# Moving small pieces of work between three busy engines in a kernel with a recurrence

## The edit

Weights: step 0 of the quantising (a reduction), steps 1 and 2 (small), 3 and 6 (elementwise) move from the end of a step's sums to places behind the spread of h or ahead of it. Tokens: the fourth of four parts is scaled and rounded by VectorE. Steps 5, 6 and 7: four direct pairs and four staged tiles in place of three and six; the fourth pair is written by TensorE right behind the third, and reduced inside tanh. ScalarE sums ten rows of h in steps 5 to 7 and nine in step 8, in place of eight. In the tail 11 repeats in place of 14.

```diff
@@ -87,15 +87,16 @@
         GATE_STEPS = (PEAK_STEP, PEAK_STEP + 1, PEAK_STEP + 2)
         magnitudes_at = (range(0, 4, 2), range(4, EARLY_MAGNITUDES, 2))
         TOKEN_PARTS = 4
+        SCALAR_TOKEN_PARTS = 3
         SIDE_BANKS = 2
         half_step = -(-PLAIN_PER_STEP // 2)
         plain_chunks = [(a, min(b, T)) for t in range(PLAIN_STEPS) for a, b in (
             (PLAIN_PER_STEP * t, PLAIN_PER_STEP * t + half_step),
             (PLAIN_PER_STEP * t + half_step, PLAIN_PER_STEP * (t + 1)))]
 
-        DIRECT_PAIRS = {FIRST_TILE_STEP: 1, FIRST_TILE_STEP + 1: 3, FIRST_TILE_STEP + 2: 3, FIRST_TILE_STEP + 3: 3, PEAK_STEP: 2}
-        STAGED_TILES = {t: 6 for t in range(FIRST_TILE_STEP, PEAK_STEP)}
-        STAGED_SLOTS = {5: (0, 1), 6: (2,), 7: (3,), 8: (4, 5)}
+        DIRECT_PAIRS = {FIRST_TILE_STEP: 1, FIRST_TILE_STEP + 1: 4, FIRST_TILE_STEP + 2: 4, FIRST_TILE_STEP + 3: 4, PEAK_STEP: 2}
+        STAGED_TILES = {t: 6 if t == FIRST_TILE_STEP else 4 for t in range(FIRST_TILE_STEP, PEAK_STEP)}
+        STAGED_SLOTS = {6: {5: (0, 1), 6: (2,), 7: (3,), 8: (4, 5)}, 4: {6: (0,), 7: (1,), 8: (2, 3)}}
         PAIRS = sum(DIRECT_PAIRS.values()) + sum(STAGED_TILES.values()) // 2
 
         def direct_before(t):
@@ -304,7 +305,7 @@
         X_BANKS = 2
         HALVES = ((0, 1), (2, 3))
 
-        SCALAR_H_ROWS = {1: 1, 2: 4, 3: 2, 4: 2, 5: 8, 6: 8, 7: 8, 8: 8}
+        SCALAR_H_ROWS = {1: 1, 2: 4, 3: 2, 4: 2, 5: 10, 6: 10, 7: 10, 8: 9}
         SCAN_X_EARLY = range(FIRST_TILE_STEP + 1, PEAK_STEP + 1)
         POOL_NEGATES_H = range(FIRST_TILE_STEP + 1, PEAK_STEP + 1)
         VECTOR_ROWS = {0: OWN // 2, 9: 3, 10: 2}
@@ -536,8 +537,8 @@
                 elif t in GATE_STEPS:
                     for n in gates_in_slot(t, slot):
                         gate_tile(n)
-                elif slot in STAGED_SLOTS:
-                    for i in STAGED_SLOTS[slot]:
+                elif t in STAGED_TILES:
+                    for i in STAGED_SLOTS[STAGED_TILES[t]].get(slot, ()):
                         tile_for_scalar(t, i)
 
             pe.wait_ge(ones_set, 1)
@@ -603,6 +604,8 @@
                         if n == 0 and g == half[0]:
                             if DIRECT_PAIRS.get(t, 0) > 2:
                                 pair_for_vector(t, 2)
+                            if DIRECT_PAIRS.get(t, 0) > 3:
+                                pair_for_vector(t, 3)
                             keep_clock(t, 1)
                     if n == 0:
                         if t == PEAK_STEP:
@@ -661,8 +664,11 @@
             def fold_h_rows(u):
 
                 act.wait_ge(low_copied[H], G * (u + 1))
+                first = OWN - SCALAR_H_ROWS[u]
                 act.wait_ge(h_negated[1], u + 1)
-                for n in range(OWN - SCALAR_H_ROWS[u], OWN):
+                for n in (*range(max(first, OWN // 2), OWN), *range(first, OWN // 2)):
+                    if n == first and n < OWN // 2:
+                        act.wait_ge(h_negated[0], u + 1)
                     row = links[H][:, n, 0:CHAIN - 1]
                     nc.scalar.activation(row, row, ACT.Copy, accum_out=h_sums[:, n:n + 1]).then_inc(h_rows_summed, 1)
 
@@ -685,7 +691,7 @@
             def bias_tokens():
 
                 act.wait_ge(hs_scaled, 1)
-                for i in range(TOKEN_PARTS):
+                for i in range(SCALAR_TOKEN_PARTS):
                     nc.scalar.activation(token_part(i), token_part(i), ACT.Identity, scale=inv[:, HS:HS + 1],
                                          bias=round_bias[:, 0:1]).then_inc(tokens_biased, 1)
 
@@ -952,6 +958,7 @@
                 after(n_back)
                 n_again = op(v.tensor_tensor(again[:, :], guesses, back[:, :], ALU.subtract))
                 op(v.tensor_tensor(term[5], flat(coeff[:, :, :]), back[:, :], ALU.subtract))
+                pair_peak(t, 3)
                 after(n_low)
                 for part in range(2):
                     if part:
@@ -1057,7 +1064,12 @@
 
             def unbias_tokens(parts):
                 for i in parts:
-                    dve.wait_ge(tokens_biased, i + 1)
+                    if i < SCALAR_TOKEN_PARTS:
+                        dve.wait_ge(tokens_biased, i + 1)
+                    else:
+                        dve.wait_ge(hs_scaled, 1)
+                        after(op(v.tensor_scalar(token_part(i), token_part(i), inv[:, HS:HS + 1], ROUND_BIAS,
+                                                 ALU.mult, ALU.add)))
                     v.tensor_scalar(token_part(i), token_part(i), ROUND_BIAS, None, ALU.subtract) \
                         .then_inc(tokens_ready, 1)
 
@@ -1101,6 +1113,8 @@
                 if 0 < t <= PLAIN_STEPS:
                     state_peak(2 * t - 2)
                     state_peak(2 * t - 1)
+                for step in {1: (1, 2), 2: (3,), 3: (6,)}.get(t, ()):
+                    dequantise(step)
                 if t == FIRST_TILE_STEP:
                     unbias_tokens(range(TOKEN_PARTS))
                 if t > FIRST_TILE_STEP:
@@ -1108,8 +1122,9 @@
 
             def weights_side(t):
 
-                for step in ((0, 1, 2), (3,), (4, 5, 6))[t] if t < 3 else ():
-                    dequantise(step)
+                if t == 2:
+                    dequantise(4)
+                    dequantise(5)
 
             def late_side(t):
 
@@ -1145,6 +1160,8 @@
                     scale_states()
                 if t:
                     prefix_sums(X, t, 1)
+                if t == 1:
+                    dequantise(0)
                 dve.wait_ge(quarters_ready, t + 1)
                 spread(v, H, t, h_quarters[:, :, first_rows], first_rows).then_inc(h_diag_ready, 1)
                 spread(v, H, t, h_quarters[:, :, late_rows], late_rows).then_inc(h_late_diag_ready, 1)
@@ -1323,7 +1340,7 @@
             pe.wait_ge(own_gs_integers, 1)
             keep_clock(12, z_own)
             pe.wait_ge(peak_ready, 2)
-            keep_clock(14, z_own)
+            keep_clock(11, z_own)
             for half, ready in enumerate((first_o_ready, last_o_ready)):
                 pe.wait_ge(ready, 1)
                 for m in range(M):
```

## The computation

```python
def step(prev_h, xw_t):
    next_h = jnp.tanh(xw_t + prev_h @ Wh)          # 32 steps over the tokens
    return (next_h, next_h)
# feed-forward on the states: 4-bit weights, 16-bit activations
x = act_qdq(x)                                     # scale from the peak of all states
up = act_qdq(x @ lpbq_dequant(w_up).T)             # act_qdq: scale from max|.| over the whole tensor
gate = act_qdq(x @ lpbq_dequant(w_gate).T)
sig = fixed_qdq_u16(jax.nn.sigmoid(gate))
gate = act_qdq(gate * sig)
o = act_qdq(gate * up)
return o @ lpbq_dequant(w_down).T                  # added to the kernel's x
```

## Baseline

| | before |
|---|---|
| median of 3 runs | 419.22 us (418.01 to 420.81) |
| the profiled execution's own time | 417.74 us |
| its span on the slowest core | 415.9 us |
| VectorE (DVE) busy | 390.9 us, 94% |
| ScalarE (ACT) busy | 378.5 us, 91% |
| TensorE matmul (PE) busy | 344.1 us, 83% |
| GpSimd (POOL) busy | 98.4 us, 24% |

### Profiler output for the unedited kernel

The page is one execution under the profiler, slowest core; times in us unless marked ns, Lnnn a source line. Parts: engine busy times, 40 slices in busy tenths (PEclk is TensorE's granted clock), DMA queues, the critical chain, the costliest instruction groups (busy, mean ns, idle before and its releaser), DMA issues. The chain is left out here.

```text
span 415.9 us, 5063 instructions; the slowest of 8 cores (413.3 to 415.9 us)
## 1 busy us (share of the span) xinstructions
PE 344.1 (83%) x1648; PEld 252.7 (61%) x1648; DVE 390.9 (94%) x614; ACT 378.5 (91%) x807; POOL 98.4 (24%) x75
## 2 busy tenths in 40 slices
PE   6757786884784597999999999996989879989797
PEld 5656575774664375576576576574576564665356
DVE  8999999999999999999999999999999999899984
ACT  8877898899899999899999999998899999998981
POOL 1654023014024124026036036026021110000001
PEclk9986997799997879899999999999899999999888
DMA  8500000000000000000000000000000000000000
GB/s 199 189 2 1 0 2 0 0 2 0 2 0 0 1 2 0 1 2 1 0 2 0 0 2 1 0 2 1 0 2 1 0 2 1 0 2 0 0 0 27
DMA packets 1898, 4.62 MB, mean 11 GB/s; under 512 B 464, under 2 KB 1104, under 8 KB 1744
## 3 DMA queue, kind: packets, MB, share of 16 engines
q1 hardware_dynamic: 1872, 4.30, 3.7%
HBM read 4.04 MB, written 0.26 MB: 10 GB/s over the span
## 5 line engine op out<-in xcount | busy, mean ns | idle before, releaser
L659 ACT ACTIVATE x_links<-x_links 128x384 f32<-128x384 f32 x163 | 85.0, 531 | 0.0
L390 POOL TENSOR_SCALAR x_links<-x_links 128x1016 f32<-128x1016 f32 x22 | 35.8, 1628 | 147.0 <-DVE x_links L896 141.7
L906 DVE TENSOR_REDUCE h_sums<-h_links 128x8 f32<-128x3064 f32 (+3 forms) x18 | 56.1, 3123 | 0.0
L495 PE MATMUL side<-hs_all,wT 128*128 128x512 f32 x96 | 49.1, 623 | 5.8 <-DVE y_amax L1077 3.0
L896 DVE TENSOR_TENSOR_SCAN x_links<-keep,x_grid_part 128x1024 f32<-128x1024 f32 x22 | 51.5, 2340 | 1.0 <-ACT x_grid_part L627 1.0
L896 DVE TENSOR_TENSOR_SCAN h_links<-keep,h_grid_part 128x1024 f32<-128x1024 f32 x22 | 49.2, 2278 | 3.0 <-ACT h_grid_part L627 3.0
L467 PE MATMUL h_prod<-ones,bias_in 128*128 128x512 f32 x154 | 42.7, 427 | 7.0 <-ACT h_links L635 7.0
L635 ACT COPY x_links<-x_prod 128x512 f32<-128x512 f32 x44 | 36.9, 857 | 8.8 <-PE x_prod L445 8.4
L284 POOL TENSOR_TENSOR x_diag<-mask,x_piece 128x2048 fp32r<-128x2048 f32 x10 | 36.4, 3650 | 32.6 <-DVE h_links L896 31.9
L641 ACT ACTIVATE x_links<-x_links 128x512 int8<-128x512 uint8 x22 | 42.9, 1950 | 0.6
L467 PEld LDWEIGHTS h_prod<-ones,bias_in 128*128 128x128 f32 x154 | 29.6, 195 | 17.4 <-ACT h_links L635 8.2
(11 more groups left out here) (214 smaller groups left out, 1011.2 us busy)
## 6 DMA issues: line engine op xcount, KB each, us to landing
hs_all<-in_xT_all SPq DMA_DIRECT2D x1, 2048.0 KB, 11.8
gate<-in_w_ffn SPq DMA_DIRECT2D x1, 576.0 KB, 12.9
gate<-in_x_rep SPq DMA_DIRECT2D x1, 352.0 KB, 3.1
gate<-in_wx_rep SPq DMA_DIRECT2D x1, 256.0 KB, 3.4
gate<-in_wh_rep SPq DMA_DIRECT2D x1, 256.0 KB, 5.5
xT_own<-in_xT_own SPq DMA_DIRECT2D x1, 256.0 KB, 13.0
out<-o_sum SPq DMA_DIRECT2D x2, 128.0 KB, 1.7
wx<-in_wx SPq DMA_DIRECT2D x1, 64.0 KB, 4.4
```

The source lines that it names most:

```text
L390: nc.gpsimd.tensor_scalar(minus_slots(c)[:, rows, 0:P - 1], prefix_slots(c)[:, rows, 0:P - 1], -1.0, 1.0, ALU.mult, ALU.mult).then_inc(don ...
L495: nc.tensor.matmul(side[n % SIDE_BANKS], wT[:, j, m, :], token_chunk(c), start=True, stop=True).then_inc(y_ready, 1)
L659: nc.scalar.activation(row, row, ACT.Copy, accum_out=xw[:, u, n:n + 1]).then_inc(x_scalar_rows, 1)
L906: return v.tensor_reduce(h_sums[:, rows], links[H][:, rows, 0:CHAIN - 1], AX.X, ALU.add)
```

## Timing with the edit

The kernel now needs 4.0% more time.

The changed kernel takes 435.34 us (median of 4 runs, 433.98 to 437.55) against 419.3 us before: 1.0396 times the time, 95% interval 1.0367 to 1.0425. It is 16 us slower.

The account below looks back on a forecast made before the run. The prediction took VectorE to bound the recurrence, with steps 5 to 7 held by VectorE, ScalarE and TensorE. Its terms, 7.7 - 1.5 - 2.3 - 0.4 = +3.5 us, gave 422.7 us, range 416 to 427.

Parts of the forecast that it names:

- Direction and chain: Steps 5 to 7: TensorE waits for the third reduction, writes two tiles, then makes repeats; x product later, ScalarE without slack.
- The price of a step: Steps 5 to 7: x product 3.8 us later, less 1.2 us from two staged tiles; about +2.6 us each, +7.7 in all.
- the 1.5 us of step 8: Step 8: smaller staged reductions and one row of h less on VectorE, a gain of 1.5 us.
- The term for two tiles and the repeats: TensorE in step 6: after waiting to 225.3, two tiles of 1.0 us, then twelve repeats of 3.33 us, to 229.6.
- The pair's price at full clock: TensorE, steps 5 to 7: writing the fourth pair's two tiles takes 1.0 us.
- The wait: TensorE in step 6: would wait from 222.64 to about 225.3 for VectorE's reduction of the third pair.
- The small gains: Outside the pairs: step 8 -1.5 us, weight work -2.3 us, tail -0.4 us.
- the weight work: 2.15 us in step 0, moved partly into idle places of 0.48, 0.66, 0.65 and 0.53 us; -2.3 us in all.
- the tail: Three of 56 repeats of 0.145 us go, and the down products wait for them; -0.4 us.
- The ten rows on ScalarE: Steps 5 to 7: two rows of h leave VectorE's sum, 0.8 us, and cost ScalarE 1.0 us.
- the token part: Token scaling and rounding: claimed to give about nothing.
- The strongest way to the other side: Steps 5 to 7: repeats overlap waits, ScalarE's chain moves under 1 us a step, gains win; about 415.5 us.

## Review

### Why the prediction was wrong

**The main cause.** The change is 16 us slower because TensorE, which runs its program in order, must wait for VectorE's reduction of the third pair before it writes the fourth, and that reduction stands behind VectorE's sum of h. The wait is 3.26 us in step 5 and 2.73 us in steps 6 and 7. Behind it TensorE's granted clock is often low (0.60 over the next 7.7 us in step 5 of the slowest core), and the fourth pair and twelve repeats that nobody reads stand there, ahead of the x product that ScalarE needs. With the pairs and staged tiles put back alone the kernel took 418.88 us (1.0029 times before, where the change took 1.0396). With the same twelve repeats moved ahead of the fourth pair it took 424.59 us, and with the third pair reduced ahead of the sum of h, which cut the wait to 1.32 us, 425.67 us.

**Direction and chain: right.** The prediction said that the change would make each of steps 5 to 7 later by a wait for the third reduction, two tiles and then the repeats ahead of the x product, and that ScalarE has no slack behind it. The traces show that chain in that order.

**The price of a step: here the prediction failed, and by this it missed some 9 of 12.6 us.** With the pairs and staged tiles put back the ratio to before falls by 0.0367, or 15.3 us; the prediction had 7.7 us for them, less most of the 1.5 us of step 8. The prediction put +2.6 us on each of three steps: the next x product 3.8 us later (its own terms, to 229.6 from 226.0 us, make 3.6), less 1.2 us for two staged tiles. On the slowest core the x product of step 5 came 8.1 us later: ScalarE's wait for it rose from 0.98 to 8.11 us and stood behind 1.0 us more of rows. Steps 6 to 8 together took 113.3 us there and 106.0 to 107.6 us on the other seven cores, against 93.3 before. Three terms of the sum were too small:

- The clock. The term for two tiles and the repeats, 1.0 + 3.33 us, was read from rows at full clock and put behind a new gap of 2.7 us. On the slowest core they took 2.80 + 4.93 us. What the clock alone cost shows in the last of the three steps: behind the same wait of 2.73 us seven cores kept the full clock and took 34.6 or 34.7 us for step 8, the slowest core did not and took 37.7 us. Three times such a loss is about half of that core's 20 us.
- The pair's price at full clock. From its first matmul to what stands behind it a pair holds TensorE for 1.42 us; the prediction had 1.0 us.
- The wait. Counted from where TensorE could have gone on, 1.42 us behind the start of the third pair, the fourth pair started 3.8 us later in step 5 and 3.3 us later in steps 6 and 7; the prediction had 2.7. In step 5 the two staged reductions ahead of the sum of h are still those of step 4, of 1.7 us each, where steps 6 and 7 have 1.2.

So the price was too low even without the clock: on the three cores that kept the full clock behind the wait of step 6, step 7 took 34.5 to 34.7 us against 30.8, which is +3.8 us. With the gap cut to 1.32 us by reducing the third pair earlier, the repeats took 3.30 us and step 6 took 33.2 us, +2.3 us.

**The small gains: wrong, and about 3 us of the miss.** The prediction took -2.3 us for the weight work, -0.4 for the tail and -1.5 for step 8. With pairs and rows as before, only the weight moves, the token part and the tail are left, and the kernel took 418.55 us, 1.0014 times before with an interval of 0.9990 to 1.0038. The idle places were real, but the time taken off VectorE elsewhere was not all its own. In step 0 tanh starts 1.8 us earlier, but its clamp, one small operation, took 1.60 in place of 0.17 us beside GpSimd's negation. In step 2 VectorE waited, by the core, 1.0 to 2.1 us for TensorE and 1.2 to 2.8 us for ScalarE's rows, where these waits had been 0 to 1.2 us and none. By the end of step 3 the median core was 1.6 us later than before, not earlier. The tail's gain did come: its stretch from the last peak to the last output sum is 0.67 us shorter in the change (425.68 to 433.09 against 405.25 to 413.33), as the repeats now end with the data that the products behind them wait for; in the time of the whole kernel this can't be seen. Step 8 got no shorter in the change, as it began with the late x product of step 7. Its row moved to ScalarE was no gain either: with the pairs put back, nine rows there made step 8 0.4 us longer than eight.

**The ten rows on ScalarE and the token part: as forecast, about nothing.** With the pairs as before, the kernel took 418.88 us with ten rows and 418.55 us with eight. The token part was not measured by itself.

**The strongest way to the other side** was that the repeats overlap with waits that come anyway. In the order of the change they stand behind the wait and cannot; put ahead of it they do, and that was worth half to two thirds of the loss, though not all of it.

What stays open: with the repeats ahead and the fourth pair reduced earlier in tanh the kernel took 422.69 us, still 5 us over before. Steps 6 to 8 hold 2.6 us of that. Step 5 starts 0.3 to 3.5 us later than before, core against core, with a median of 2.2. Most of this is not the pairs', since with pairs and rows as before it was 1.6 us; it is there at the end of step 3 already, in kernels that have the moved weight work in common, and which of the waits in steps 2 and 3 weighs most was not told apart.

### What to carry to other kernels

When work is added to an engine that runs in order, look at what the new instruction waits for and at what stands behind it in the program: three microseconds of wait cost up to seven a step, since filler matmuls and the fed engine stood behind. Put filler ahead of a wait, not behind it. And give the matmuls behind a new gap two prices, one at each clock: a gap of 1.3 us left them at full clock here, one of 3.3 us did not, and gaps of 1.9 to 2.7 us did on some cores and not on others. The kernel's time is that of the slowest core, so it pays the higher price.

### What the runs showed of the hardware

- A wait of 3.26 us on TensorE in steps that had run at a granted clock of 1.00 brought it to 0.60 on one core and 0.80 on another in the stretch behind it. Behind a wait of 2.73 us in the next two steps five cores and then one core had slow matmuls (a pair held TensorE for up to 2.80 in place of 1.42 us), and three cores and then seven had none. With the wait cut to 1.32 us all eight cores agreed within 0.1 us a step.
- A VectorE clamp of 128 x 16 elements grew from 0.17 to 1.60 us beside a GpSimd negation in SBUF, and a VectorE scaling of 128 x 36 elements from 0.17 to 0.45 us, each ending with the negation. A VectorE reduction of 128 x 1536 elements was not stretched: begun 0.95 us into such a negation of 1.60 us it took 1.74 us, and begun ahead of one 1.72 us. To shorten VectorE's work ahead of such a clamp gained 0.4 of 1.8 us.
